# Unread bf16 matmuls in the drop box and in the preparation of the last attention

### What does this kernel compute?

```python
# layer 2: drop box
pooled = x.mean(axis=(2, 3))
M = sigmoid(relu(pooled @ w1.T) @ w2.T)
T = one_hot_of(top_k(M, 38))          # channels that are masked
h, w = divmod(argmax(x over H*W), W)  # of each channel
S = 1 - in_box(5 x 5 around h, w)
x = where(T > 0, x * S * (H * W / S.sum()), x)
# layer 3: attention over N = 3136 pixels
q, k, v = Wq @ x, Wk @ x, Wv @ x
out = v @ softmax(q.T @ k).T + x
```

### What was edited?

Two helpers issue matmuls of `sel` by `sel` in bf16 whose results nothing reads. `keep_busy` (96 x 96 weights, 384 columns, into bank 7) is called 14 times ahead of the wait for the pooled sums and 64 times behind the logits of the drop box, both on TensorE alone. `keep_busy_between` (96 x 32 weights, 384 columns, into partitions 96 to 127 of bank 2, where the stacks use partitions 0 to 95) stands behind each of the 54 score chunks of the preparation's loop.

```diff
+                def keep_busy(count):
+                    for _ in range(count):
+                        mm(ps[0:KP, 7, 0:4 * KP], sel[:, 0, 0, :], sel[:, :, :, :].rearrange("p i a c -> p (i a c)"), start=True, stop=True)
+                def keep_busy_between():
+                    mm(ps[KP:128, 2, 0:4 * KP], sel[:, 0, 0, 0:32], sel[:, :, :, :].rearrange("p i a c -> p (i a c)"), start=True, stop=True)
+
+                keep_busy(14)
                 pe.wait_ge(s_pool, pr + 1)
                 mm(ps[0:64, 0, 0:1], w1[:, :], st[:, 0:1], start=True, stop=True).then_inc(s_hid, 1)
                 pe.wait_ge(s_hida, pr + 1)
                 for i in range(2):
                     r = slice(32 * i, 32 * i + 32)
                     mm(ps[C * i:C * i + C, 1, 0:C], hidden[r, 0:1].broadcast_to([32, C]), w2[r, :], start=True, stop=True).then_inc(s_zr, 1)
+                keep_busy(64)
...
                             score_chunk(sum(map(len, GROUPS0[:e])) + j)
+                            keep_busy_between()
                             if e >= 1:
                                 prepare(j)
```

### What does the profiler show before the change?

How to read it: one execution, slowest core, us unless ns; L and a number is a source line. 1 busy time by engine, 2 the same in 40 slices (tenths; PEclk the granted TensorE clock), 3 DMA queues, 4 the chain that set the end, 5 groups by cost and what they waited for, 6 DMA issues and landing times.

```text
span 9103.1 us, 241633 instructions
## 1 busy us (share of the span) xinstructions
PE 8018.3 (88%) x105962; PEld 4130.9 (45%) x105962; DVE 5570.9 (61%) x9800; ACT 4965.2 (55%) x9349; POOL 3947.5 (43%) x2198
## 2 busy tenths in 40 slices
PE   5898988989889898998979989799897988979889
PEld 3444544445434454453544535445354453544534
DVE  3656747567475674755747567475664756657566
ACT  4455554645546555564555645556465564655645
POOL 1452634526345263452624526245262542625436
PEclk9898998989989999998999989889898998989989
DMA  0000000000000000000000000000000000000000
GB/s 12 9 9 8 2 9 9 9 8 2 16 2 9 8 2 16 2 9 8 2 15 2 9 8 2 15 2 9 8 2 15 2 9 8 2 15 2 9 1 9
DMA packets 14555, 67.83 MB, mean 7 GB/s; under 512 B 8672, under 2 KB 9408, under 8 KB 9408
## 3 DMA queue, kind: packets, MB, share of 16 engines
q1 hardware_dynamic: 13504, 52.37, 1.5%
HBM read 26.67 MB, written 25.69 MB: 6 GB/s over the span
## 4 chain that ended last, share of the span: by engine, by line
PE 67%; DVE 15%; ACT 7%; POOL 5%; issue 5%; SPq 1%; POOLq 0%; DMA 0%; ACTq 0%; DVEq 0%
PE ps L858 20%; PE ps L825 11%; PE ps L847 10%; PE ps L869 5%; DVE nm L1175 5%; POOL psum L408 3%; DVE nmax L995 3%; PE ps L754 2%; PE ps L748 2%; PE ps L635 2%; DVE ex L1004 2%; PE ps L640 2%; PE ps L786 2%; PE ps L683 2%; PE ps L656 2%
## 5 line engine op out<-in xcount | busy, mean ns | idle before, releaser
L1175 DVE TENSOR_REDUCE nm<-ps 128x1 f32<-128x448 f32 x5600 | 3326.1, 621 | 1201.3 <-PE ps L825 1180.4
L408 POOL TENSOR_TENSOR psum<-p 128x896 f32<-128x896 f32 x1344 | 2823.5, 2101 | 2192.1 <-ACT p L594 2192.1
L594 ACT ACTIVATE p<-ps 128x448 f32<-128x448 f32 (+1 forms) x5600 | 2734.5, 541 | 1894.2 <-PE ps L847 1839.9
L858 PE MATMUL ps<-p,vt 128*32 128x448 f32 x22400 | 2749.5, 543 | 7.5 <-ACT acc L601 6.0
L825 PE MATMUL ps<-kst,qst 96*32 96x448 bf16 x21952 | 2274.1, 376 | 111.8 <-DVE nm L1175 110.8
L847 PE MATMUL ps<-qst,kst 99*32 99x448 bf16 x21952 | 1717.6, 356 | 13.2 <-ACT qst L582 13.2
L825 PEld LDWEIGHTS ps<-kst,qst 96*32 96x32 bf16 x21952 | 701.1, 96 | 1227.1 <-DVE nm L1175 526.5
L847 PEld LDWEIGHTS ps<-qst,kst 99*32 99x32 bf16 x21952 | 717.5, 97 | 671.0 <-ACT p L594 209.7
L858 PEld LDWEIGHTS ps<-p,vt 128*32 128x32 f32 x22400 | 754.2, 111 | 424.3 <-ACT p L594 75.6
L869 PE MATMUL ps<-psum,ones 128*32 128x224 f32 x10752 | 824.7, 353 | 36.6 <-POOL psum L413 36.6
L371 POOL TENSOR_TENSOR ex<-ex,rden 128x784 f32<-128x784 f32 x256 | 414.4, 1641 | 1007.5 <-DVE rden L1017 1007.5
(11 more groups left out here) (187 smaller groups left out, 8436.2 us busy)
## 6 DMA issues: line engine op xcount, KB each, us to landing
x<-in_x SPq DMA_DIRECT2D x16, 1568.0 KB, 6.4
out<-y SPq DMA_DIRECT2D x16, 1568.0 KB, 5.1
vec<-in_qkv_b SPq DMA_DIRECT2D x24, 0.1 KB, 1.5
sel<-in_sel SPq DMA_DIRECT2D x1, 144.0 KB, 2.4
spread<-in_spread SPq DMA_DIRECT2D x1, 128.0 KB, 2.5
wproj<-in_proj_w SPq DMA_DIRECT2D x8, 4.0 KB, 1.7
wfc<-in_fc_w SPq DMA_DIRECT2D x3, 32.0 KB, 2.0
wqk<-in_WqT SPq DMA_DIRECT2D x6, 2.0 KB, 1.9
```

Source lines behind the costliest of these rows:

```text
L408: nc.gpsimd.tensor_tensor(psum2[:, kk % RS, :, :], p[:, 2 * kk % RING, :, :], p[:, (2 * kk + 1) % RING, :, :], ALU.add).then_inc(s_p2s, 1)
L594: nc.scalar.activation(p[0:m, t % RING, i, :], ps[0:m, score_bank(b, t, i), 0:BQ], ACT.Exp).then_inc(s_p, 1)
L858: last = mm(ps[r:r + 32, 4, 0:BQ], vt[:, t, r:r + 32], p[:, t % RING, r // C, :], start=t == 0, stop=t == TILES - 1)
L1175: v.tensor_reduce(nm2[0:m, g, i, e:e + 1], ps[0:m, chunk_bank("chunk", n), 0:EC], X_AXIS, ALU.max).then_inc(s_m, 1)
```

### How long did it take before?

| what | value |
| --- | --- |
| median of 3 (range) | 9113.98 us (9096.83 to 9121.54) |
| profiled execution, its time / its span | 9104.85 us / 9103.1 us |
| mean granted TensorE clock | 0.919 |
| TensorE matmul busy | 8018.3 us (88%) |
| VectorE busy | 5570.9 us (61%) |
| ScalarE busy | 4965.2 us (55%) |
| GpSimd busy | 3947.5 us (43%) |
| share of the chain that ended last: TensorE, VectorE | 67%, 15% |

### What was expected?

The prediction took TensorE at a lowered clock as the bound where the change acts. Gains of 10 and 4 us less 1.5 us for fillers made 12.5 us x 16 = 200 us: 8915 us, 8800 to 9040 in 8 of 10 cases.

### Did it help?

Change in run time: -1.3%.

The changed kernel takes 8990.69 us (median of 4, 8985.09 to 8993.70) against 9114.06 us (median of 4, 9096.83 to 9121.54): a ratio of 0.9867 with a 95% interval of 0.9849 to 0.9884, so 123 us or 1.3% faster. The traced execution spans 8983.3 us; the mean granted clock went from 0.919 to 0.961.

What follows compares the result with a forecast made beforehand.

Steps and rivals of the forecast that it cites:

- The bound: Where the change acts: TensorE at a lowered clock; at full clock VectorE sets the 6.65 us of a preparation chunk.
- The sum of the forecast: Per pair: 10 us from score chunks plus 4 us, less about 1.5 us for fillers: 12.5 us, x 16 = 200 us.
- The term of the score chunks: Preparation: half the pairs lose four chunks to low clock, others one or two; 2.75 x 3.72 us = 10 us a pair.
- The price of the fillers: Box and preparation: fillers cost back about 1.5 us a pair, as gaps mostly take up eight fillers' 1.6 us a chunk.
- The start and the second pass: Slow beginning of the preparation and slow first steps of the second pass: 4 us more a pair gained.
- The box: Drop box: clock expected to survive it; 64 fillers take 13 us at the outside, about TensorE's 11.51 us wait.
- The way to the other side: Box and preparation: clock falls anyway, fillers cost 0.36 us each, about 15 us a pair: 9350 us; chance of slower 0.10.

### Why was the prediction right in kind and too large in size?

The change puts unread matmuls, the fillers, into each of the sixteen pairs of images: 78 in the drop box, where TensorE waits for VectorE, and one behind each of 54 score chunks in the preparation of the last attention. The main cause of the gain is the TensorE clock in that preparation, held by the columns of the 54 fillers between the score chunks. With those alone the kernel took 8995.28 us against 9103.31, nearly all of the gain of the whole change (8990.69 against 9114.06). With 8 columns in each of them instead of 384, and the box's fillers as they were, it took 9035.23 us. With the fillers of the box alone it took 9053.13 us: they are worth 50 us by themselves and next to nothing beside the others. The forecast was 8915 us, 200 us faster; the kernel became 123 us faster.

Below, the start of a pair is the stretch from its first query matmul to its first score chunk. The score chunks are the stretch from there to the transposes of the row maxima, and a long pair is one in which that stretch took over 55 us. A chunk of the preparation holds queries, values, stacks and eight score chunks.

**The bound was named rightly for the low clock, too simply for the full one.** The forecast was that the preparation is bound by TensorE, busy throughout, at half clock and would run at VectorE's pace at full clock. Before, one chunk of the preparation took 10.37 us where the clock was low, with TensorE busy for 9.71 us of it; after, it takes 7.26, and the score chunks take 43.3 us in all sixteen pairs instead of 44.7 to 56.6. But a chunk at full clock without fillers, 6.65 us, was not VectorE's pace: TensorE was busy 4.55 of 5.00 us there and VectorE 4.08, and in the changed kernel VectorE waits up to 0.77 us for TensorE within such a chunk. VectorE sets the pace at the end, where only score chunks are left (4.96 of 5.00 us).

The sum of the forecast was 10 us a pair for the score chunks and 4 for the start and the first steps of the second pass, less 1.5 for the fillers: 12.5 us. The traced executions differ by 119.8 / 16 = 7.5 us a pair. Each of the three terms was set too favourably.

**The term of the score chunks, 2.75 chunks of 10.37 - 6.65 = 3.72 us or 10 us, came out at about 8.4.** The stretch became 102.4 / 16 = 6.4 us shorter, with the price of the fillers in it. That price is read at the 33rd of the 56 score chunks, at full clock both times. With the box's fillers alone, in the first pair, it began 305.41 - 280.83 = 24.6 us into the stretch:

```profile
305.41 0.37 PE L836 MATMUL ps<-kst,qst 96*32 96x448 bf16 x4
...
324.24 1.01 PE L848 MATMUL ps<-ident,nmp 128*3 128x128 bf16 x8 [2.07 <-DVE nmp L1230]
```

In the changed kernel it began 3089.63 - 3063.03 = 26.6 us into it:

```profile
3089.63 0.37 PE L836 MATMUL ps<-kst,qst 96*32 96x448 bf16 x4
...
3106.32 1.01 PE L848 MATMUL ps<-ident,nmp 128*3 128x128 bf16 x8 [2.07 <-DVE nmp L1231]
```

So the fillers cost 2.0 us up to there. Behind it they cost nothing as long as both held the full clock: from the next stack matmuls to the fifth score chunk after them both took 3.19 us. At full clock without fillers the whole stretch would then take an estimated 24.6 + 16.7 = 41.3 us, with the 16.7 us that the changed kernel takes from the 33rd on. Against that, the seven long pairs of the kernel before (55.9 us in the mean) lost 14.6 us, and four chunks, 14.9 us, were forecast. The nine short ones (44.9 us) lost 3.6 us, where one or two chunks, 3.7 to 7.4 us, were forecast, and there were seven long pairs and not eight. In the short pairs the clock fell mostly towards the end, where queries and values are done. In one of them a block of stacks with eight score chunks took 880.97 - 874.34 = 6.63 us, against 3095.74 - 3090.45 = 5.29 us at full clock, and a score chunk alone 0.65 us against 0.56. Such stretches lose less than the 3.72 us of a chunk with queries and values. That a pair at a clock of 0.84 took 43.41 us, as long as one at 1.00 with fillers (43.29), does not make its late fall free: it lost about what the fillers cost.

**The price of the fillers was set too low.** They were to cost 1.5 us a pair in all, as gaps would mostly take them up. They cost 2.0 us in the score chunks and 13.5 / 16 = 0.8 in the box. They lengthen a chunk at full clock from 6.65 to 7.26 us, with half the columns to 6.94 and with 8 columns to 6.66, so the price goes with the columns. In a chunk without fillers TensorE was idle for 0.45 of 5.00 us, 0.6 us a chunk. By the 10.60 us that 64 fillers took at full clock in the box, eight of them take an estimated 1.3 us. Half of that would nearly have fitted and still cost 0.29 us, so the gaps do not take up all that their sum would hold.

**The start and the second pass.** 4 us a pair were forecast for the two together, which is the largest miss of the three. The start gave 31.1 / 16 = 1.9 us, and the second pass nothing: the clock still falls while TensorE waits for the row maxima ahead of it. The first sixteen score matmuls of the second pass take 1.77 us in the kernel before and in the changed one:

```profile
2596.63 1.77 PE L847 MATMUL ps<-qst,kst 99*32 99x448 bf16 x16 [0.83 <-ACT qst L582]
```

```profile
3108.16 1.77 PE L858 MATMUL ps<-qst,kst 99*32 99x448 bf16 x16 [0.83 <-ACT qst L582]
```

Together the measured terms are 8.4 - 2.0 - 0.8 + 1.9 = 7.5 us a pair.

**The box.** The clock was to survive the box. It did in 5 of 16 pairs; in the others it fell to 0.50 in the wait of some 2.3 us for the pooled sums, between the 14 fillers and the 64, or just behind it, and rose again while the 64 ran. Those then took up to 13.14 us instead of 10.60, more than the 11.5 us of VectorE's chain, so the box grew by 13.5 us in sixteen pairs. Start and box together gave 17.6 us in the traced executions; the medians with and without the box's fillers, measured at different times, differ by 4.6 us.

**The way to the other side** was that the clock would fall all the same and each filler cost 0.36 us at half rate, 9350 us. No pair of the changed kernel did so. Its working was also uneven: 1.73 / 4 x 384 / 448 is 0.37 us, and at that price the 64 fillers of the box would overrun the 11.5 us by 12 us and not by 5.

Seen from the clock alone, about 775 us of half clock went away: before, (1 - 0.919) x 2 x 9103.1 = 1475 us of it, after, 700. The gain of 123 us is a sixth of that, since much of the time at half clock was in the shadow of VectorE, and since fillers take time themselves. The Trainium skill, in "TensorE: Matmul & The Clock Gate" under Terms, prices throttled time by the share of the clock that is missing; by that the estimate would be 775 x 0.5 = 390 us. This case's runs differ from that figure, and the measurement decides.

### What carries over to other kernels?

Where TensorE's clock falls because its short bursts wait for another engine, unread matmuls in those waits can hold it, as those of 384 columns did here and those of 8 did not; they must stand among the bursts that lose the clock, and a full clock at the start of them does not last. Price a stretch at low clock by who sets the pace in that stretch: ask for each part of it how long it takes at either level, and count what the fillers cost against it. Where the repetitions of a loop fall differently, as here seven of sixteen pairs early and nine late, one repetition of each kind must be read before a sum is made. Two sets of fillers that hold the same clock do not add up: here 108 us and 50 us by themselves, 123 us together.

### What did the runs show of the hardware?

In a long pair of the kernel before, TensorE was busy 49.67 of the 57 us from 2544 to 2601 us, 5.00 of 5.00 in parts of it, and the clock stayed at 0.50 throughout; it rose in the second pass:

```profile
2544.00:2601.00 57.00, 49.67 (x295) 17.23 (x298) 33.44 (x62) 17.18 (x36) 4.89 (x4) 0.50 0.00 1
```

With the same score matmuls and a filler behind each score chunk, it held 1.00 at 4.65 of 5.00 us busy. So the busy time in the profile did not tell here whether the clock would rise, while columns streamed in the gaps did keep it.

Waits of 0.15 to 0.69 us for a PSUM bank came before the falls in the score chunks: no long idle time was needed. The Trainium skill, in "TensorE: Matmul & The Clock Gate" under "A second HAM failure mode: psum-queue depth-cycling", describes such a kernel, whose short idle times between groups of matmuls that cycle through banks make the clock swing. The traces here agree that the clock falls in such a stretch, with a mean of 0.52 to 0.84 over the score chunks without fillers; in the long pairs it did not swing back before the second pass.

Which pairs fall early was not steady: seven of sixteen before, four with the box's fillers alone, in the traced executions. It goes with what lies ahead of the score chunks. Before, the seven long pairs are among the eight whose start took 13.0 us or more. With the box's fillers alone and with 8 columns in the preparation's fillers, all four pairs whose box had held 1.00 throughout fell early, and one of the 28 others. What makes the difference stays open. The kernels that lose the clock also spread more from run to run (9085.29 to 9115.01 us before, in seven runs) than the one with 192 columns (8981.26 to 8985.16, in four).
